# Row additions of the spline stage in seven pieces, and another order of work in its last turn

**Trace summary.** The page is one execution under the profiler, slowest core; times in us unless marked ns, Lnnn a source line. Parts: engine busy times, 40 slices in busy tenths (PEclk is TensorE's granted clock), DMA queues, the critical chain, the costliest instruction groups (busy, mean ns, idle before and its releaser), DMA issues. The chain is left out here.

```text
span 3415.3 us, 32598 instructions
## 1 busy us (share of the span) xinstructions
PE 1691.5 (50%) x7891; PEld 1167.2 (34%) x7891; DVE 2460.9 (72%) x7059; ACT 1119.9 (33%) x2188; POOL 2138.4 (63%) x1991
## 2 busy tenths in 40 slices
PE   0136000666462004766400554299828788885763
PEld 0024000555331004666400222166514444444653
DVE  6769677555499677999799887466648888884442
ACT  0000344222121005777311111234327778782000
POOL 6763777577666776666000677677367777750776
PEclk9999555788676556887655666555558878786555
DMA  8393344011278755444183322244354444430332
GB/s 348 124 362 102 93 107 104 27 40 38 75 259 282 265 181 157 145 144 144 71 290 125 89 88 83 62 154 148 109 108 110 110 112 124 110 85 26 100 96 70
DMA packets 169844, 449.73 MB, mean 132 GB/s; under 512 B 41713, under 2 KB 71926, under 8 KB 169699
## 3 DMA queue, kind: packets, MB, share of 16 engines
q1 hardware_dynamic: 94264, 259.32, 22.6%
q0 software_dynamic: 62720, 124.22, 14.4%
q10 hardware_dynamic: 12714, 64.64, 4.8%
HBM read 220.85 MB, written 231.72 MB: 133 GB/s over the span
## 5 line engine op out<-in xcount | busy, mean ns | idle before, releaser
L801 POOL DMA_INDIRECT out_x<-f_row,tail_idx x392 | 414.7, 1058 | 487.4 <-DVE f_row L1845 264.6
L793 POOL DMA_INDIRECT dense_xd<-in_x,dst_idx x196 | 253.0, 1291 | 109.4 <-issue 59.6
L793 POOL DMA_INDIRECT at_hg<-h_table,src_idx x196 | 225.7, 1152 | 132.7 <-ACT at_h L1552 71.2
L2283 PE MATMUL kan_val<-kan_cube,w_kan 128*128 128x512 f32 (+1 forms) x672 | 282.9, 581 | 16.4 <-DVE kan_cube L2170 16.3
L801 POOL DMA_INDIRECT h_table<-t_d,tail_idx x196 | 226.9, 1158 | 74.3 <-issue 57.2
L2096 POOL DMA_INDIRECT kan_hd<-d_rows,place_dst x196 | 221.7, 1131 | 60.0 <-issue 60.0
L793 POOL DMA_INDIRECT l_got<-wide_rows,edge_no x196 | 185.9, 949 | 115.3 <-issue 59.4
L793 POOL DMA_INDIRECT kan_ys<-out_x,src_idx x196 | 218.6, 1115 | 59.7 <-issue 59.4
L793 POOL DMA_INDIRECT l_yd<-out_x,dst_idx x196 | 192.4, 981 | 69.7 <-issue 59.4
L2283 PEld LDWEIGHTS kan_val<-kan_cube,w_kan 128*128 128x128 f32 x672 | 138.8, 209 | 171.2 <-issue 98.9
L961 PE MATMUL f_join_candidates<-tail_steps,f_join_marks 128*128 128x393 bf16 x336 | 119.9, 504 | 141.4 <-DVE f_join_rows L1007 141.1
(11 more groups left out here) (443 smaller groups left out, 5789.0 us busy)
## 6 DMA issues: line engine op xcount, KB each, us to landing
bulk_rows<-in_x SPq DMA_DIRECT2D x55, 896.0 KB, 5.9
out_x<-bulk_rows ACTq DMA_DIRECT2D x55, 896.0 KB, 4.6
h_table<-more_zeros SPq DMA_DIRECT2D x36, 704.0 KB
h_table<-table_zeros SPq DMA_DIRECT2D x35, 704.0 KB
x_src<-l_got SPq DMA_DIRECT2D x28, 448.0 KB, 3.1
x_dst<-dense_xd SPq DMA_DIRECT2D x28, 448.0 KB, 3.6
at_xs<-x_src SPq DMA_DIRECT2D x28, 448.0 KB, 3.5
at_xd<-x_dst SPq DMA_DIRECT2D x28, 448.0 KB, 3.5
```

The lines of the kernel that those rows point to most:

```text
L793: pool.indirect_dma_start(out[:, k, :], None, table, bass.IndirectOffsetOnAxis(ap=idx[:, t:t + 1], axis=0)).then_inc(sem, 16)
L801: pool.indirect_dma_start(table, bass.IndirectOffsetOnAxis(ap=idx[:, t:t + 1], axis=0), rows[:, k, :], None, bounds_check=N - 1, oob_is_er ...
L2283: ins = nc.tensor.matmul(val_rows[slot][:, a:b], m.w_kan[:, n, :], part[:, a:b], start=n == 0, stop=n == parts - 1)
```

**Old kernel.**

| what | before |
| --- | --- |
| time, median of 3 | 3415.19 us (3413.93 to 3415.51) |
| profiled execution | 3417.05 us, span 3415.3 us |
| DVE busy | 2460.9 us (72%) |
| POOL busy | 2138.4 us (63%) |
| PE busy | 1691.5 us (50%) |
| ACT busy | 1119.9 us (33%) |
| cube multiplications of the spline stage (DVE, L2170) | 168 of 1089 ns |
| first and last start of the addition to `yd` (DVE, L2135) | 2499.9 and 3048.7 us |

**Task.**

```python
h = jnp.maximum(_layernorm(x, axis=-1), 0.0)      # x already holds the third layer's sum
x = x + _L3_gnn_ref(h, edge_index, W, a, base_weight, spline_weight)
...
HW = h @ W
HW_KAN = _kan(h, base_weight, spline_weight)      # silu(h) @ base.T + b_splines(h) @ spline.T
s_src = HW @ a[:Fout, 0]
s_dst = HW @ a[Fout:, 0]
e = jax.nn.leaky_relu(s_src[row] + s_dst[col], ALPHA)
```

**Patch.** Each of the two row additions becomes seven additions of 128 columns, of which the last one signals. In the last turn's second half DVE does the features of group NG-3 ahead of the normalise of group NG-1 rather than behind it and the part of the score; everywhere else the order stays.

```diff
-                v.tensor_tensor(yd[slot][:, :, :], yd[slot][:, :, :], hd[slot][:, :, :], ALU.add).then_inc(s_x3, 1)
+                for k in range(G):
+                    ins = v.tensor_tensor(yd[slot][:, k, :], yd[slot][:, k, :], hd[slot][:, k, :], ALU.add)
+                ins.then_inc(s_x3, 1)
                 dve.wait_ge(s_ys[slot], i * (16 * G) + 16 * G)
                 dve.wait_ge(s_d[slot], i * 16 + 16)
-                v.tensor_tensor(ys[slot][:, :, :], ys[slot][:, :, :], d[slot][:, :, :], ALU.add).then_inc(s_x3_src, 1)
+                for k in range(G):
+                    ins = v.tensor_tensor(ys[slot][:, k, :], ys[slot][:, k, :], d[slot][:, k, :], ALU.add)
+                ins.then_inc(s_x3_src, 1)
...
             def body(i, first):
                 for slot in (0, 1):
+                    last = i * 2 + slot == NG - 1
+                    if last:
+                        features(i - 1, slot, i * 2 + (slot - 2), False)
                     normalise(i, slot, first)
                     if not (first and slot == 0):
                         part_of_score(i * 2 + slot - 1)
-                    if not first:
+                    if not (first or last):
                         features(i - 1, slot, i * 2 + (slot - 2), False)
```

**Predicted.** The prediction took the loop of DVE and ACT to bound the spline stage, not the gathers. It summed 3415.2 + 17.5 (pieces) + 5 (last turn) = 3437.7 and forecast 3437.5 us, between 3426 and 3450.

**Outcome.** The edit cost 0.85% of the run time.

The changed kernel took 3444.51 us (median of 4 runs, 3440.36 to 3447.55) against 3414.56 us for the kernel before in the same comparison: a ratio of 1.0085, 95% interval 1.0073 to 1.0097, so it is slower by 30 us. The profiled execution took 3442.91 us with a span of 3441.2 us, 25.9 us above the span before.

A forecast was written before the change was run, and what follows sets the result against it.

The forecast's parts named there:

- The bound: Spline stage: the loop of DVE and ACT, not the gathers, sets the pace, 20.29 us from group to group.
- The strongest rival: Spline stage: gathers are the real limit, pieces free about 1 us per group, 3390 us; faster by over 0.2% got 0.08.
- shorter pieces may shorten the held gather: Gather beside the second addition, 1.77 us against 0.94 for others: pieces may shorten it, gaining nothing while DVE's loop is longer.
- The price of a piece: Row additions: 128-column pieces follow each other every 0.19 us, seven take 1.34 us, adding 0.35 us per addition.
- the term of 0.7 us per group: Two row additions in pieces: 0.7 us more per group, some 25 of 28 groups count, +17.5 us.
- The last turn: Reordered end of the spline stage: DVE idles before the values, the last normalise comes later, about +5 us.
- The sum: Whole kernel: 3415.2 + 17.5 + 5 = 3437.7 us; slower by over 0.2% got 0.85.

**Why the prediction was right.**

**The bound was named rightly.** The forecast was that DVE's loop with ACT, and not the gathers, sets the pace of the spline stage, so that work put in front of the row statistics adds its full length. The main cause of the 30 us is this: seven additions of 128 columns take 1.41 us of DVE's time where one of 896 columns takes 0.99, twice per group, and the time from group to group rises by that, from 20.29 to 21.11 us. DVE's waits didn't shrink to make room: in the whole stage it waits 64.1 us for ACT's squares, where it waited 64.0. Over 24 steady groups it makes 20.0 us of the 25.9 us by which the profiled span grew. With the pieces alone, the last turn in the old order, the kernel took 3438.61 us against 3412.53, with the same period of 21.12 us.

**The strongest rival fell.** The rival was that the gathers are the limit, so that pieces, by freeing POOL, gain. POOL waits for nothing in the steady part before and after the change, and the gather beside the additions went from 1.77 to 2.59 us, exactly as much as the period grew. But with the additions in pieces and three of seven `hd` gathers left out from the third turn on, POOL idled 6.45 us in every steady group and the period stayed at 21.17 us (3441.03 us in all). With whole additions and four row statistics more per group, whose results nobody reads, the gather beside the additions stayed at 1.77 us, and the period still rose by 0.64 us and the time to 3434.50 us. DVE's time on the loop costs, whatever it does to POOL. One thought of the forecast did fail: that shorter pieces may shorten the held gather. They lengthened it, by 0.82 us, and that cost nothing, since the gathers aren't the limit.

**The price of a piece was somewhat low.** The forecast took 0.19 us between pieces, from a 128-column instruction of 279 ns less 0.09 us of overlap; the trace shows 0.20 us and 1.41 us from addition to addition, so the term of 0.7 us per group measured 0.82. (Seven times 0.19 is 1.33 and not the 1.34 us of the forecast; that is half a microsecond of its sum.) It gave 20.0 us in 24 steady groups and 0.8 in the last one, where 17.5 were summed up for 25. The Trainium skill, VectorE: DVE Perf Modes, § The TRN2 errata, gives 58 cycles plus one per element at 0.96 GHz for an instruction from SBUF to SBUF. An estimate by that row is 0.194 us for 128 columns and 0.994 us for 896; the trace has 0.20 and 0.99 as the spacing of starts, so it agrees for spacing, not for the length of one record (287 ns). The same section of the Trainium skill says that many small tiles pay a latency per tile; this agrees, for the 0.42 us lost per addition are six more starts of 0.07 us.

**The last turn costs what was summed up.** In the last turn the spline values of the last group but two were put ahead of the last group's normalise. The forecast was about +5 us, because ACT copies the input of those values only behind its own normalising, so that DVE stands idle in front of them, while the last normalise, which used to fill that wait, comes later. The trace shows DVE idle for 5.82 us before it clips that input, and for 4.07 us more until ACT's last normalise is done, a wait that was 5.01 us before and the only long one there. With that reordering alone the end of the stage, from the last instruction for the last group but three to that for the last group, took 53.23 us where it was 48.09, +5.1 us, and the kernel 3420.21 us against 3412.53. In the changed kernel the same stretch is 54.07 us, since the last group's pieces add 0.8 us to it.

**The sum** was 3437.7 us, the forecast 3437.5, which lies 7 us below the measured 3444.5. Of this, 3.3 us come from the piece's price (20.8 us where 17.5 were summed up). The rest is about the difference between medians (30 us) and profiled executions (25.9 us), which the run-to-run spread of 3440.4 to 3447.6 us doesn't let one assign.

**What to carry to other kernels.**

Before an instruction is cut into pieces, find out whether its engine's program order is the loop that sets the pace: if so, each extra start is paid in full (here 0.07 us, twelve times in each of 24 groups, some 20 us), and the pieces gain nothing unless a consumer waits for the first of them, which here only the last one signals. An engine that waits for nothing isn't thereby the bound: POOL waited for nothing at periods of 20.29, 20.93 and 21.11 us, and its gathers lasted longer as the period grew. Only taking work from it, which left the period as it was, showed that it wasn't the limit. Work moved forward in an engine's order pays only if its inputs are there; look at what the producing engine does just then, and at what used to fill the wait.

**What the runs showed of the hardware that was not expected.**

A gather that POOL begins while DVE adds two tensors of SBUF lasts until well behind the addition, and pieces hold it longer, though not always. In the kernel before the gather begun at 3029.51 ended at 3031.28, 0.83 us after the second whole addition (3029.37 + 1.08). After the change the one begun at 3048.39 ended at 3050.98, 0.81 us after the last of the pieces that ran from 3047.26 to 3050.17, though seven or more pieces had ended in between; so it goes in all 24 steady groups. Beside the row statistics, which read one tensor, the gathers last 0.94 us.

An addition or multiplication that follows at once need not keep a gather waiting. In the kernel before, the gather begun at 3040.59, beside the first of two whole multiplications, ended at 3041.92, before the second one did (3042.10). In the changed kernel's third group, gathers begun beside pieces as close to each other lasted 0.94 and 0.99 us:

```profile
3040.01 2.09 DVE L2170 TENSOR_TENSOR kan_cube<-kan_cube,kan_near_dve 128x896 f32<-128x896 f32 x2
3040.59 1.33 POOL L793 DMA_INDIRECT kan_ys<-out_x,src_idx  x1 [0.30 <-issue]
```

```profile
2540.44 1.50 DVE L2136 TENSOR_TENSOR kan_yd<-kan_yd,kan_hd 128x128 f32<-128x128 f32 x7 [8.06 <-DMA kan_yd<-y_dst]
2540.56 0.99 POOL L2096 DMA_INDIRECT kan_hd<-d_rows,place_dst  x1 [0.30 <-issue]
2541.86 0.94 POOL L2096 DMA_INDIRECT kan_hd<-d_rows,place_dst  x1 [0.30 <-issue]
2541.90 1.53 DVE L2141 TENSOR_TENSOR kan_ys<-kan_ys,kan_d 128x128 f32<-128x128 f32 x7
```

The Trainium skill, SBUF — State Buffer, § Who interferes with whom, says that a DVE instruction with two SBUF inputs contends with a GpSimd instruction that reads SBUF. The 1.77 us beside an addition and the 0.94 us beside the statistics agree. For DVE's two-port modes the same section of the Trainium skill says that whoever issues first has the shared ports for the whole instruction. If that held for additions too, a gather should get in between two pieces: in the third group it does, in the 24 steady groups the 2.59 us speak against it. What tells the two cases apart is open.
